# Cross attention and routed FFN: the down products of the last two experts from rounded parts, and a shorter set-up of the selection

## The edit

For experts 6 and 7 ScalarE rounds w2 to `fp32r` (hi), VectorE subtracts to get lo, and VectorE does both for the hidden activations; the down pass then has three products hi*hi, hi*lo and lo*hi for each fp32 one. The range of the selection is set with two VectorE steps less, and the first comparison multiplies by the range itself. `x_sb` and `v_pad` move to memory that the new tiles use later.

```diff
+        hid_hl = sb("hid_hl", [P, 2, FC, CAP], F32R)
+        w2_hl = sb("w2_hl", [P, 2, FC, D], F32R)
...
+        def w2_piece(w, c):
+            return w[:, 2 * c:2 * c + 2, :]
+        def w2_parts(e):
+            if e == E - 2:
+                return w2_hl[:, 0], w2_hl[:, 1]
+            return [w[0][:, :, :].rearrange("p c f -> p (c f)").rearrange("p (c d) -> p c d", c=FC) for w in (w1_hi, w1_lo)]
...
+            def round_w2(e, c):                                   # ScalarE
+                if c == 0:
+                    act.wait_ge(w_in[e % NW], 32 * (e // NW + 1))
+                    if e == E - 1:
+                        act.wait_ge(up_full, FC * e)
+                act.copy(w2_piece(w2_parts(e)[0], c), w2_piece(w2_sb[e % NW], c)).then_inc(w2_rounded, 1)
...
                 elif what == "DOWN" and f >= FC - W1_PIECES and e + 2 < E:
                     round_w1(e + 2, f - (FC - W1_PIECES))
+                elif what == "DOWN" and f < FC // 2 and e == E - 3:
+                    round_w2(e + 1, f)
+                elif what == "DOWN" and f >= FC // 2 and e == E - 2:
+                    round_w2(e + 1, f - FC // 2)
...
-            dve.tensor_scalar(big_diag, ident[:, :], big1[:, 0:1], None, ALU.mult).then_inc(rt_dve, 1)
+            dve.tensor_scalar(big_diag, ident[:, :], big1[:, 0:1], 2.0 ** -101, ALU.mult, ALU.max).then_inc(rt_dve, 1)
...
-            seq(dve.tensor_scalar(rng[:, :], big2[:, 1:2], 2.0, 2.0 ** -100, ALU.mult, ALU.max))
-            seq.wait()
-            seq(dve.tensor_scalar(rng[:, :].bitcast(U32), rng[:, :].bitcast(U32), -1.0,
-                                  float((254 + BITS - 1) << 23), ALU.mult, ALU.add))
-            seq.wait()
-            seq(dve.tensor_scalar(cur[:, 0, :], sc[:, 0, :], rng[:, 0:1], None, ALU.mult))
+            seq(dve.tensor_scalar(rng[:, :].bitcast(U32), big2[:, 1:2].bitcast(U32), -1.0,
+                                  float((254 + BITS - 2) << 23), ALU.mult, ALU.add))
             seq.wait()
...
-                if k == 0:
+                if k == 0 and e == 0:
+                    dve.scalar_tensor_tensor(cmp[:, :, :], sc[:, 0, :].unsqueeze(1).broadcast_to([P, NT, NB]), rng[:, 0:1],
+                                             thr0[:, :].unsqueeze(2).broadcast_to([P, NT, NB]), ALU.mult,
+                                             ALU.is_ge).then_inc(cmp_ready, 1)
+                    seq(dve.tensor_scalar(cur[:, 0, :], sc[:, 0, :], rng[:, 0:1], None, ALU.mult))
...
+            def split_w2(e, c):                                   # VectorE
+                hi, lo = w2_parts(e)
+                dve.wait_ge(w2_rounded, FC // 2 * (e - (E - 2)) + c + 1)
+                dve.tensor_tensor(w2_piece(lo, c), w2_piece(w2_sb[e % NW], c), w2_piece(hi, c).bitcast(F32),
+                                  ALU.subtract).then_inc(w2_split, 1)
+            def split_hid(e, c):
+                part = slice(2 * c, 2 * c + 2)
+                dve.wait_ge(gelu_done, FC * e + 2 * c + 2)
+                if c == 0 and e == E - 1:
+                    dve.wait_ge(down_full, E - 1)
+                seq(dve.tensor_copy(hid_hl[:, 0, part, :], hid[:, part, :]))
+                seq.wait()
+                dve.tensor_tensor(hid_hl[:, 1, part, :], hid[:, part, :], hid_hl[:, 0, part, :].bitcast(F32),
+                                  ALU.subtract).then_inc(hid_split, 1)
...
                 elif what == "SPLIT":
                     dve.wait_ge(hT_ready, e + 1)
                     dve.tensor_tensor(hT_hl[:, 1], hT[:, :, :], hT_hl[:, 0].bitcast(F32), ALU.subtract).then_inc(hT_split, 1)
+                elif what == "UP" and e >= E - 2 and n % 2:
+                    if e == E - 2:
+                        split_w2(e, n // 2)
+                    split_hid(e, n // 2)
+                elif what == "DOWN" and e == E - 2 and n >= FC // 2:
+                    split_w2(e + 1, n - FC // 2)
...
-                for f in range(f0, f0 + 2):
+                if e >= E - 2:                                    # TensorE
+                    c = f0 // 2
+                    pe.wait_ge(hid_split, FC // 2 * (e - (E - 2)) + c + 1)
+                    pe.wait_ge(w2_split, FC // 2 * (e - (E - 2)) + c + 1)
+                    for f in range(f0, f0 + 2):
+                        for k, (a, b) in enumerate(HALVES):
+                            ins = pe.matmul(out_bank[:, h * D:(h + 1) * D], hid_hl[:, a, f, h * P:(h + 1) * P], w2_parts(e)[b][:, f, :],
+                                            start=(f == 0 and k == 0), stop=(f == FC - 1 and k == len(HALVES) - 1))
+                for f in range(f0, f0 + 2) if e < E - 2 else ():
```

More of the change, by code:

```diff
@@ L95, in xattn_routed_ffn @@
         G_COL, B_COL = E * FC, E * FC + KC
-        x_sb = sb("x_sb", [P, NB, D])
         c_sb = sb("c_sb", [P, 2, GB, D])
@@ L109, in xattn_routed_ffn @@
         rem = sb("rem", [P, 2, KC, GT])
-        v_pad = sb("v_pad", [P, 2, GB, NH, 2 * DH])
         mx = sb("mx", [P, 2, NH])
@@ L173, in xattn_routed_ffn @@
             xT = early.enter_context(nc.sbuf_tensor("xT", [P, KC, GT], F32))
+            v_pad = early.enter_context(nc.sbuf_tensor("v_pad", [P, 2, GB, NH, 2 * DH], F32))
+            x_sb = early.enter_context(nc.sbuf_tensor("x_sb", [P, NB, D], F32))
         w_late = [sb(f"w_late{n}", [P, 2 * KC * F]) for n in range(NW - 1)]
@@ L386, in xattn_routed_ffn @@
         w1_split = sem("w1_split")
+        w2_rounded = sem("w2_rounded")
+        w2_split = sem("w2_split")
+        hid_split = sem("hid_split")
         up_full = sem("up_full")
@@ L939, in select_pass @@
             def select_pass(e, k):
-                if k == 0:
+                if k == 0 and e == 0:
[3 more added lines that the diff above has]
+                    seq(dve.tensor_scalar(cur[:, 0, :], sc[:, 0, :], rng[:, 0:1], None, ALU.mult))
+                    seq(dve.tensor_scalar(sc[:, 1:, :].rearrange("p e b -> p (e b)"),
+                                          sc[:, 1:, :].rearrange("p e b -> p (e b)"), rng[:, 0:1], None, ALU.mult))
+                elif k == 0:
                     dve.tensor_tensor(cmp[:, :, :], cur[:, 0, :].unsqueeze(1).broadcast_to([P, NT, NB]),
                                       thr0[:, :].unsqueeze(2).broadcast_to([P, NT, NB]), ALU.is_ge).then_inc(cmp_ready, 1)
-                    if e == 0:
-                        seq(dve.tensor_scalar(sc[:, 1:, :].rearrange("p e b -> p (e b)"),
-                                              sc[:, 1:, :].rearrange("p e b -> p (e b)"), rng[:, 0:1], None, ALU.mult))
                 else:
```

## What the kernel has to compute

```python
x = x + attn(layernorm(x), ctx, ctx)              # 16 x 128 tokens, D 256, 16 heads, fp32
feat = x.reshape(2048, 256)
norm = layer_norm(feat) ; scores = norm @ centroids.T            # 8 experts
taken = none
for e in range(8):                                 # balanced assignment, 256 tokens each
    idx[e] = top_k(where(taken, -inf, scores[:, e]), 256) ; taken |= idx[e]
for e in range(8):
    h = layer_norm(feat[idx[e]])                   # 256 x 256
    h = gelu(h @ w1[e] + b1[e])                    # 256 x 1024
    out[idx[e]] = feat[idx[e]] + h @ w2[e] + b2[e] # 256 x 256
x = x + out
```

## Baseline

| what | value |
|---|---|
| median of 3 runs | 365.79 us (365.38 to 366.41) |
| the profiled execution's own time | 368.76 us |
| span of the profile | 366.9 us |
| TensorE matmul busy | 301.7 us, 82% |
| VectorE / ScalarE / GpSimd busy | 211.9 / 167.3 / 150.1 us |
| mean granted clock of TensorE | 0.909 |
| chain that ended last | PE 61%, DMA 13%, DVE 9% |

### One profiled run, no edit

One profiled execution on the slowest core, in us unless ns is written; L12 is line 12 of the kernel. 1 busy time (PEld: TensorE's weight loads), 2 busy tenths in 40 slices (PEclk: granted clock), 3 DMA queues, 4 the chain that ended last, 5 costly groups with the idle time before them and its releaser, 6 DMA issues.

```text
span 366.9 us, 7190 instructions
## 1 busy us (share of the span) xinstructions
PE 301.7 (82%) x2505; PEld 232.7 (63%) x2505; DVE 211.9 (58%) x830; ACT 167.3 (46%) x351; POOL 150.1 (41%) x274
## 2 busy tenths in 40 slices
PE   2878678699997999999954223999998999999993
PEld 1444266376765587777743112979796979789892
DVE  2538476428955568787484675557676666651100
ACT  2344315356356557687745042335444453527330
POOL 6161500132325344445211413535656575757422
PEclk9999886989998999999995555699999999999999
DMA  7567955621341335401121961026262727370200
GB/s 216 168 173 208 252 129 158 232 69 51 101 136 50 94 88 151 144 30 63 41 78 74 350 234 59 0 59 229 89 230 86 257 69 272 104 234 14 88 29 29
DMA packets 36411, 47.11 MB, mean 128 GB/s; under 512 B 4684, under 2 KB 30616, under 8 KB 36248
## 3 DMA queue, kind: packets, MB, share of 16 engines
q1 hardware_dynamic: 33680, 40.32, 35.8%
q0 software_dynamic: 2048, 6.29, 5.6%
q10 hardware_dynamic: 648, 0.05, 0.1%
HBM read 27.57 MB, written 6.29 MB: 92 GB/s over the span
## 4 chain that ended last, share of the span: by engine, by line
PE 61%; DMA 13%; DVE 9%; issue 5%; ACT 4%; SPq 3%; POOL 2%; ACTq 1%; DVEq 0%
PE bank L1234 13%; PE bank L1248 8%; PE bank L1070 7%; DMA probs<-rows_d,idx 5%; PE bank L1125 5%; PE bank L1172 4%; PE bank L1081 3%; PE bank L1110 3%; DMA q_st<-m_rows 3%; PE bank L1095 3%; SPq L463 2%; PE bank L1209 2%; PE bank L1158 2%; PE bank L1184 2%; PE bank L1195 2%
## 5 line engine op out<-in xcount | busy, mean ns | idle before, releaser
L1234 PE MATMUL bank<-hT_hl,w_hi 128*128 128x256 f32 x256 | 53.3, 307 | 2.6 <-DVE hT_hl L1025 2.6
L825 DVE TENSOR_REDUCE mx<-bank 128x4 f32<-128x512 f32 x64 | 43.6, 685 | 18.5 <-PE bank L1095 18.5
L664 ACT ACTIVATE probs<-bank 128x512 f32<-128x512 f32 x64 | 38.2, 596 | 34.0 <-PE bank L1110 33.3
L528 POOL TENSOR_TENSOR hml<-rem,hml 128x512 bf16<-128x512 f32 x16 | 18.3, 1154 | 66.3 <-ACT hml L611 66.3
L724 ACT ACTIVATE rem<-bank,vec_cols 128x256 f32<-128x256 f32 x64 | 30.4, 475 | 32.6 <-PE bank L1234 32.6
L1234 PEld LDWEIGHTS bank<-hT_hl,w_hi 128*128 128x128 f32 x256 | 41.4, 198 | 3.8 <-DVE hT_hl L1025 2.8
L1248 PE MATMUL bank<-w_late,rem 128*128 128x256 f32 x160 | 39.1, 387 | 0.0
L1234 PE MATMUL bank<-hT_hl,w_lo 128*128 128x256 f32 x128 | 36.9, 289 | 0.0
L1248 PEld LDWEIGHTS bank<-w_late,rem 128*128 128x128 f32 x160 | 28.8, 191 | 3.0
L1125 PE MATMUL bank<-probs,v_pad 128*32 128x128 f32 x512 | 28.2, 295 | 2.2 <-ACT oT L675 2.0
L574 POOL TENSOR_TENSOR w_lo<-w_late,w_hi 128x512 fp32r<-128x512 f32 x20 | 25.1, 1283 | 11.2 <-DVE hT_hl L1025 11.2
(11 more groups left out here) (156 smaller groups left out, 651.3 us busy)
## 6 DMA issues: line engine op xcount, KB each, us to landing
w_late<-in_L_ffn_w_dram SPq DMA_DIRECT2D x10, 1024.0 KB, 7.8
k_st<-hml SPq DMA_DIRECT2D x48, 128.0 KB, 2.4
q_st<-hml SPq DMA_DIRECT2D x48, 128.0 KB, 2.4
w_own<-in_L_ffn_w_dram SPq DMA_DIRECT2D x6, 1024.0 KB, 7.8
rows_d<-rows SPq DMA_DIRECT2D x16, 256.0 KB, 2.1
c_sb<-in_ctx_dram SPq DMA_DIRECT2D x4, 512.0 KB, 4.0
x_sb<-in_x_dram SPq DMA_DIRECT2D x4, 512.0 KB, 7.3
c_sb<-in_L_ffn_b_dram SPq DMA_DIRECT2D x1, 1024.0 KB, 5.7
```

The source lines that it names most:

```text
L528: pool.tensor_tensor(hml[:, n, 2, :, c, :], halves(rem[:, n, c, :]), hml[:, n, 1, :, c, :], ALU.subtract).then_inc(l_ready, 1)
L664: act.activation(probs[:, n % 4, :], t_bank[n % 2][:, :], ACT.Exp, scale=SCALE).then_inc(exp_done, 1)
L825: dve.tensor_reduce(mx[:, i % 2, sub * HQ:(sub + 1) * HQ], s_bank[n % 2][:, :].rearrange("p (h k) -> p h k", h=HQ), AX.X, ALU.max).then_in ...
L1234: ins = pe.matmul(bank[4 + n % 2][:, 0:CAP], w1_hl[a][:, c, f * P:(f + 1) * P], hT_hl[:, b, c, :], start=(c == 0 and k == 0), stop=(c == K ...
```

## On the chip

New time over old: 1.014, so slower.

| | before | after |
|---|---|---|
| median | 365.59 us (363.84 to 366.41, 4 runs) | 370.49 us (369.58 to 371.67, 4 runs) |
| ratio | | 1.014, 95% interval 1.0091 to 1.0189 |
| profiled execution / its span | 368.76 / 366.9 us | 371.67 / 369.8 us |
| mean granted clock | 0.909 | 0.904 |
| PE / DVE / ACT / POOL busy | 301.7 / 211.9 / 167.3 / 150.1 us | 299.7 / 227.5 / 171.3 / 151.7 us |

The change makes the kernel 1.4% slower, 4.9 us by the medians, 3.3 to 6.9 us by the interval. Measured again beside the kernel before on another occasion the ratio was 1.0113 (1.0029 to 1.0197). TensorE is busy 2.0 us less, VectorE 15.6 us more.

The account below looks back on a forecast made before the run. The prediction took TensorE to bound the kernel where the change acts. Its terms were 365.8 - 1.1 + 2.2 + 0.5 + 0.1 - 0.3 = 367.2 us, 8 in 10 between 365.4 and 369.2.

Parts of the forecast that it names:

- by which wait: Before up pass 7: three w2 subtractions ahead of the activations' split on VectorE start that pass 2.2 us later.
- The saving: Down passes of experts 6 and 7: about 1.1 us less on the path for the last, none for the one before.
- The selection: Set-up of the selection: two steps fewer, partly offset by a longer first comparison, 0.3 us gained.
- The step that failed first: Up pass 7: starts 2.2 us later, with no added time counted for its matmuls.
- The step that failed second: Up pass 6: VectorE's load may make the last hidden part a microsecond late, counted as 0.5 us.
- The 0.1 us for expert 7's hidden parts: Expert 7: the same chain of hidden subtractions on VectorE as in up pass 6, counted as 0.1 us lost.
- The way to the other side: Expert 7's split hidden again, both down passes gain: about 363.3 us; chance of faster by over 0.3% 0.12.

## Review

### Why the prediction was wrong

**The main cause.** The kernel became slower by 4.9 us (ratio 1.014) mainly because preparing the parts for the last two experts keeps TensorE waiting, and the waits cost twice. The w2 subtractions of expert 7 stand ahead of the split of its activations on VectorE: up pass 7, the up pass of expert 7, starts 5.42 us after the transposes of its gathered rows instead of 3.46. TensorE is idle for 2.55 us of it, its granted clock falls to 0.50, and up pass 7 takes 7.72 us instead of 6.06. With that split put ahead of the subtractions, and nothing else changed, the stages from the start of up pass 6 to the last matmul took 27.54 us instead of 30.72 (26.56 in the kernel before) and the kernel 1.0061 of the time before. The other cause is VectorE and GpSimd slowing each other during up pass 6: from its start to the end of the transposes it takes 1.69 us more. Only 1.15 us was saved in the last down pass and 0.40 us in the selection.

**That the prediction said slower, and by which wait, held.** It put up pass 7 2.2 us later (2.1 by its own times) because of three subtractions behind ScalarE's roundings; the trace has that very chain and 1.96 us. Part of the closeness is luck: the three took 2.26 us with GpSimd's addition of b2 beside them, and 1.90 us in the kernel where that addition came earlier.

**The saving held.** 1.1 us was forecast for the down pass of the last expert and nothing for the one before it; the last went from 6.92 to 5.77 us. The selection was forecast at 0.3 us and gained 0.40 us in the trace.

**The step that failed first: a wait was added to the path, and the work behind it was left at its old price.** The prediction moved up pass 7 by 2.2 us and kept it at 6.06 us. It took 7.72 us in one profile and 7.63 in another. With 21 matmuls that nobody reads put into the wait, up pass 7 still began 5.42 us after the transposes but took 6.31 us at full clock. So 1.4 us of the 1.66 is the clock; the other 0.25 us stays with full clock too, in each kernel where up pass 7 begins after a wait (6.31 to 6.33 us). It is probably the start of a pass that no longer overlaps the one before: in the kernel before the first matmuls of up pass 7 start at 347.27, 0.35 us before the chain of waits begins to count it.

**The step that failed second: VectorE's load in up pass 6, counted as 0.5 us, stood for a loss of 1.69 us.** The prediction took 0.69 us for every subtraction and took the gather's landing as fixed, since it "waits for GpSimd". But GpSimd subtracts in SBUF just then. VectorE's subtractions beside it took 1.66 and 1.78 us, GpSimd's four 6.05 us instead of 5.03. Both chains that can end the first half of down pass 6 moved. The one that ended last was VectorE's: the last hidden part was ready at 343.1, six matmuls, 0.95 us, still stood behind it, and the gather had landed by about 343.6, so TensorE did not wait for it. With GpSimd's subtractions left out and GpSimd waiting instead, each VectorE subtraction took 0.69 us and the half pass ran without a wait: VectorE's load alone, the reason that the prediction gave, cost nothing there. But the gather kept TensorE waiting 1.19 us. Taking one of the two chains away wins only 0.8 us: 0.79 us in that kernel, 0.75 us where expert 6's w2 subtractions had left up pass 6. No run took both away, so that the whole 1.69 us is theirs is read from the trace and not shown by a run.

The Trainium skill, "SBUF — State Buffer", section "Who interferes with whom", says that a VectorE `tensor_tensor` whose two inputs lie in SBUF contends with a GpSimd instruction that reads SBUF, for ports that only one of the two engines can hold at a time. The trace agrees: 1.66 and 1.78 us against 0.69 alone. The subtraction started at 335.34 ends 0.59 us after GpSimd has gone from its third to its fourth at 336.41, and that fourth takes 1.74 us.

**The 0.1 us for expert 7's hidden parts** was not there: down pass 7 followed up pass 7 without a wait, in 5.77 us.

**The sum.** The prediction had +1.4 us. Its terms as the traces have them: -1.15 + 1.96 + 1.69 - 0.40 = +2.1 us, plus the missing 1.66 us for up pass 7, +3.8 us. The medians say 4.9, with an interval from 3.3 to 6.9; the difference is within it. The forecast range ended at 369.2 us, 1.3 us too low.

The spans of the two profiles differ by only 2.9 us, 366.9 and 369.8. From the reduction over all scores to up pass 6 they differ by just the selection's 0.40 us (132.65 and 132.25 us). The rest, 0.85 us, lies before that reduction: it starts at 201.39 in the profile before and at 200.54 after. Over all eight profiles it starts between 195.5 and 201.4, at 196.11 and 201.39 with `x_sb` and `v_pad` in their old place and from 195.51 to 200.54 with them moved. So no cost of the move can be seen, and the whole times of single executions say little about a change of 1 us; the stages say more.

The way to the other side that the prediction named, the split hidden again, was tried: with the split first and expert 6's w2 subtractions moved into down pass 5, where VectorE was idle, the kernel took 0.9926 of the time before (0.9862 to 0.9989). Its stages took 26.10 us against 26.56 before, and the selection gives 0.40 us beside that. The saving is real; it was the place of the preparation that lost it.

### What to carry to other kernels

When a change puts a wait in front of TensorE, price the matmuls behind it again: 2.55 us of idleness here cost another 1.3 to 1.4 us through the half clock, and matmuls of no use through the wait took that back. Before giving VectorE SBUF-to-SBUF work, look at what GpSimd does in the same stretch, and count both sides, the VectorE work (a subtraction at up to 2.6 times its price alone) and whatever GpSimd issues next. And compare stages of the trace: here whole times scatter by more than the change is worth. Preparation for a later step belongs behind the split that TensorE waits for, or in a stretch where the engine stands idle.

### What the runs showed of the hardware that was not expected

- The granted clock fell after 2.55 to 2.57 us of idleness in both profiles of the changed kernel, once right as the matmuls began and once 1.2 us into them, and stood at 0.50 for about 3.4 us while TensorE was busy throughout. After 2.20 us, with GpSimd's subtractions left out, and 0.75 us, with the split put first, it did not fall.
- A VectorE cast of 128x512 takes 0.42 us alone, less than the 0.69 us of a subtraction of that size; beside GpSimd's subtractions one took 1.51 us, in the kernel with expert 6's w2 subtractions moved.
- The issue of the gather, an indirect DMA on GpSimd, took 1.25 to 1.46 us while VectorE cast and subtracted in SBUF, against 0.96 and 0.98 us alone. But VectorE's work does not always cost it that: in the kernel with expert 6's w2 subtractions moved out of up pass 6 the two issues took 0.99 and 0.96 us beside VectorE's casts and subtractions, and there VectorE gave way (0.75 us for a subtraction, 0.56 us for a cast).
